# Work moved across the stage seams of a four-stage transformer kernel

## What was changed

- Four seams are touched. The weights of the router and hidden products are split in the local block, and TensorE runs the products of the first half of the tokens (`small_products(.., 0)`) at the end of it.
- In the routed block the expert weights are widened, turned and multiplied with the hidden rows for four tiles at a time; the tables of zero points are finished after the expert weights instead of before; six tiles instead of five are prepared for the rotary block; the first K and V projections run at its end.
- The rotary block starts with the rotation of K, and projects the next slot's K (into another bank) before the first scores.
- The first gate and up products run at the end of the rotary block, in a new order of tiles and halves, and the first four down products at the end of the gate/up block.

```diff
@@ local block
+                if s == NT:
+                    pool.wait_ge(g["la_high"], 1)
+                    pool.tensor_tensor(g["lal"][:, :, :], g["la_raw"], g["lah"][:, :, :].bitcast(F32), ALU.subtract)\
+                        .then_inc(g["la_low"], 1)
...
+            pe.wait_ge(turned_ready, 2 * NT)
+            small_products(pe, g, 0, 0)
+            small_products(pe, g, 1, 0)
...
+def small_products(pe, g, part, h):
+    er = NE * RANK
+    cols = slice(er, er + NE) if part == 0 else slice(0, er)
+    t = slice(h * HALF, (h + 1) * HALF)
+    pe.wait_ge(g["la_low"], 1)
+    pe.wait_ge(g["n1"]["xl_ready"], TPH * (h + 1))
+    three_passes(pe, g["ps"][0:cols.stop - cols.start, SMALL_BANK[part, h], :],
+                 lambda c: (g["lah"][:, c, cols], g["lal"][:, c, cols]),
+                 lambda c: (g["xh"][:, c, t], g["xl"][:, c, t]), DC).then_inc(g["small_done"], 1)
@@ routed block, VectorE
-            unpack_zeros(dve, g, link)
-            row_indices(dve, g, link)
+            unpack_zeros(dve, g, slice(0, 2 * GK), INTER)
             dve.wait_ge(lg_done, 1)
...
+            for h in range(NHALF):
+                tiles = slice(h * TPH, (h + 1) * TPH)
+                dve.tensor_scalar(wx[:, tiles, :].rearrange("p i (e r) -> p i e r", e=NE),
+                                  wa[:, tiles, :].unsqueeze(3).broadcast_to([P, TPH, NE, RANK]), LORA_SCALE, None, ALU.mult)\
                    .then_inc(wx_ready, 1)
...
+            def weighted_hidden(h):
+                dve.wait_ge(wxT_done, h + 1)
+                dve.wait_ge(small_ready, 2 * h + 2)
+                t = slice(h * HALF, (h + 1) * HALF)
+                dve.tensor_tensor(hwT[:, t], ps[:, WX, :], hT[:, t], ALU.mult).then_inc(hw_ready, 1)
...
+            link(unpack_zeros(dve, g, slice(DOWN_ROW, DOWN_ROW + GD), D))
+            tables_of_zeros(dve, g)
+            weighted_hidden(0)
+            for i in range(NT):
+                add(i)
+                if 0 <= i - 1 < LORA_ROWS:
+                    dve.wait_ge(rstd_ready, i)
+                    norm_rows(dve, g, n2, xn, i - 1)
+                if 0 <= i - 3 < LORA_ROWS:
+                    norm_low(dve, g, n2, XT2, i - 3)
+                if i == 1:
+                    weighted_hidden(1)
+                    row_indices(dve, g, link)
+            norm_low(dve, g, n2, XT2, LORA_ROWS - 1)
@@ routed block, TensorE
+            weights_turned(0)
+            base(4)
+            experts(0)
+            experts(1)
+            base(5)
+            weights_turned(1)
+            experts(2)
+            experts(3)
...
+            pe.wait_ge(cl_ready, DC)
+            project_context(pe, g, 0, ps[:, KV_BANKS[0], :], 0, WK).then_inc(g["proj_done"], 1)
+            rows_turned(4)
+            rows_turned(5)
+            pe.wait_ge(x_ready, 5)
+            project_context(pe, g, 1, ps[:, KV_BANKS[1], :], 0, WV).then_inc(g["vproj_done"], 1)
@@ rotary block, VectorE
-            norm_rows(dve, g, n, xn, EARLY)
-            norm_rows(dve, g, n, xn, EARLY + 1)
-            dve.wait_ge(loaded, 16 * (1 + 2 * BT))
+            dve.wait_ge(g["rope_landed"], 16)
             rotary(0, 0, 0)
...
@@ rotary block, TensorE
-            project(0, 0, 0)
-            norm_turn(pe, g, n, xn, XT, EARLY)
             project(0, 0, 1)
-            norm_turn(pe, g, n, xn, XT, EARLY + 1)
-            project_v(0, 0)
-            norm_turn(pe, g, n, xn, XT, EARLY + 2)
+            turn_v(0, 0)
+            norm_turn(pe, g, n, xn, XT, LORA_ROWS)
             project(0, 0, 2)
-            turn_v(0, 0)
+            norm_turn(pe, g, n, xn, XT, LORA_ROWS + 1)
             project(0, 0, 3)
             project(0, 0, 4)
+            project(0, 1, 0)
             pe.wait_ge(n["xl_ready"], NT)
             scores(0, 0)
...
+            pe.wait_ge(n3["xl_ready"], TPH)
+            pe.wait_ge(masked, STEPS2 * PAIRS)
+            pe.wait_ge(aT_ready, STEPS2 * PAIRS)
+            for m in range(2):
+                gate_up_products(pe, g, 0, 0, m)
@@ gate/up block
+GU_ORDER = [(0, 0), (1, 0), (0, 1), (1, 1)] + [(t, hf) for t in range(2, NTI) for hf in range(NHALF)]
...
+            pe.wait_ge(h_ready, GU_NUMBER[NTI - 2, 1] + 1)
+            pe.wait_ge(g["wdl_ready"], 1)
+            pe.wait_ge(g["hl_ready"], 1)
+            for i in FIRST_DOWN:
+                down_products(pe, g, 0, i)
```

More of the change, by code:

```diff
@@ L153, in build_program @@
                 g[name] = sbuf(first, name, [P, DC, TOK], F32R)
+            g["cs"] = sbuf(first, "cs", [P, 2, C])
+            for name in ("proj_done", "vproj_done", "rope_landed"):
+                g[name] = first.enter_context(nc.semaphore(name))
             for part in ("h", "l"):
@@ L881, in load_tables, with unpack_zeros, tables_of_zeros @@
     sp.dma_start(g["group"][:, 0, :].bitcast(I32), a["g_idx"]).then_inc(landed, 16)
-def unpack_zeros(dve, g, link):
-    zu, zq, table = g["zu"], g["zq"], g["table"]
-    down = slice(DOWN_ROW, DOWN_ROW + GD)
[L888 to L893, removed]
+def unpack_zeros(dve, g, rows, cols):
+    zu, zq = g["zu"], g["zq"]
+    dve.wait_ge(g["table_landed"], 16 * TABLE_LOADS)
+    for j in range(PACK):
+        last = dve.tensor_scalar(zu[rows, j:cols:PACK], zq[rows, 0:cols // PACK], BITS * j, 15,
+                                 ALU.logical_shift_right, ALU.bitwise_and)
+    return last
+def tables_of_zeros(dve, g):
+    zu, table = g["zu"], g["table"]
+    down = slice(DOWN_ROW, DOWN_ROW + GD)
     dve.tensor_scalar(table_rows(table)[:, :, 1, :], zu[0:2 * GK, :].rearrange("r (q n) -> r q n", q=QPIECES),
@@ L1028, in routed_lora @@
         wc = sb("wc", [P, NT, NE])
-        wx = sb("wx", [P, 2, ER])
-        hwT = sb("hwT", [P, 2, P])
+        wx = sb("wx", [P, NT, ER])
+        hwT = sb("hwT", [P, TOK])
         c_raw = sb("c_raw", [P, C_RING, HALF])
         ch, cl = g["ch"], g["cl"]
-        wb_raw, la_raw, lb, bb, iota = (g[name] for name in ("wb_raw", "la_raw", "lb", "bb", "iota"))
+        wb_raw, lb, bb, iota = (g[name] for name in ("wb_raw", "lb", "bb", "iota"))
         wh_ready = sem("wh_ready")
@@ L1117, in _ @@
             pool.wait_ge(gb_ready, 1)
-            pool.wait_ge(wx_ready, 1)
+            pool.wait_ge(wx_ready, NHALF)
             bias_added(0)
             bias_added(1)
-            for i in range(2, NT):
-                low_context(i)
[L1123 to L1127, removed]
+            low_context(2)
+            bias_added(2)
+            low_context(3)
+            bias_added(3)
+            scale_of_rows(0)
+            low_piece(pool, g, 0, 0, Q23)
+            scale_of_rows(1)
+            bias_added(4)
+            bias_added(5)
+            low_piece(pool, g, 0, 0, WV)
+            scale_of_rows(2)
+            bias_added(6)
+            scale_of_rows(3)
+            bias_added(7)
+            for i in range(4, NT):
+                low_context(i)
+                scale_of_rows(i)
             pool.wait_ge(g["tables_stored"], 33)
-            for i in range(EARLY, NT):
-                scale_of_rows(i)
         @block.scalar
@@ L1144, in high_context @@
                 act.activation(ch[:, c, h * HALF:(h + 1) * HALF], c_raw[:, u % C_RING, :], ACT.Copy).then_inc(ch_ready, 1)
[L1146 to L1152, removed]
+            router_out(0)
+            norm_high(act, g, n, XT, NT - 1)
+            hidden_out(0)
+            act.activation(wbh[:, :, :], wb_raw[:, :, :], ACT.Copy).then_inc(wh_ready, 1)
+            high_piece(act, g, 0, 0, WK)
+            router_out(1)
+            high_piece(act, g, 0, 0, Q01)
+            high_context(0)
+            hidden_out(1)
+            high_context(1)
             act.wait_ge(diff_ready, 1)
@@ L1155, in _ @@
             act.activation(gb[:, :], bb[:, :], ACT.Copy, scale=gate[:, 2:3]).then_inc(gb_ready, 1)
-            for u in range(NHALF, DC * NHALF):
+            for u in range(NHALF, 6):
                 high_context(u)
-            for i in range(EARLY):
-                if i < 2:
-                    high_piece(act, g, 0, 0, (Q23, WV)[i])
+            high_piece(act, g, 0, 0, Q23)
+            high_piece(act, g, 0, 0, WV)
+            for u in range(6, DC * NHALF):
+                high_context(u)
+            for i in range(LORA_ROWS):
                 act.wait_ge(out_done, i + 1)
@@ L1208, in _ @@
[L1208 to L1233, removed]
@@ new lines, in add @@
+            def add(j):
+                dve.wait_ge(out_done, j + 1)
+                dve.wait_ge(xb_ready, j + 1)
+                dve.scalar_tensor_tensor(x[:, j, :], ps[:, OUT[j % 5], :], gate[:, 2:3], x[:, j, :], ALU.mult, ALU.add)\
+                   .then_inc(x_ready, 1)
+                dve.wait_ge(x_ready, j + 1)
+                dve.bn_stats(g["stats"][:, j, :], x[:, j, :]).then_inc(sums_done, 1)
+                dve.wait_ge(sums_done, j + 1)
+                dve.bn_aggr(g["mv"][:, j, :], g["stats"][:, j, :]).then_inc(aggr_done, 1)
+                dve.wait_ge(aggr_done, j + 1)
```

(170 more changed lines are left out.)

100 lines of the change are left out of this document (44 added, 56 removed).

## The program it belongs to

```python
# 1 local:  windowed attention over channels (8 heads, window 16)
x = x + tanh(g_xattn[0]) * local_attention(layernorm(x), ctx)
# 2 routed: 8 experts of rank 16, the top two by router logits, on a dense base
logits = xf @ W_router.T; w = top-2 of softmax(logits), renormalised
h = einsum('td,erd->ter', xf, lora_A)
lora = einsum('ter,eor,te->to', h, lora_B, w) * 2.0
x = x + tanh(g_ffn[0]) * (xf @ W_base.T + b_base + lora)
# 3 rotary: 32 query heads, 8 key/value heads of 128, keys from ctx
x = x + tanh(g_xattn[1]) * (softmax(rope(xn @ wq) @ rope(ctx @ wk).T / sqrt(128) + mask) @ (ctx @ wv)) @ wo
# 4 feed-forward on 4-bit weights, inner width 1376
x = x + tanh(g_ffn[1]) * ((silu(xn @ Wgate) * (xn @ Wup)) @ Wdown)
```

## Where the time went without the edit

| | |
|---|---|
| device time, median of 3 runs | 1064.67 us (1064.43 to 1065.08) |
| the profiled execution's own time / its span | 1063.51 / 1061.7 us |
| TensorE matmul busy (PE) | 1005.7 us, 95% of the span |
| VectorE (DVE) busy | 682.2 us, 64% |
| GpSimd (POOL) busy | 548.8 us, 52% |
| ScalarE (ACT) busy | 438.9 us, 41% |
| mean granted TensorE clock | 0.982 |

### Profiler output for the unedited kernel

One profiled execution on the slowest core, in us unless ns is written; L12 is line 12 of the kernel. 1 busy time (PEld: TensorE's weight loads), 2 busy tenths in 40 slices (PEclk: granted clock), 3 DMA queues, 4 the chain that ended last, 5 costly groups with the idle time before them and its releaser, 6 DMA issues. The chain is left out here.

```text
span 1061.7 us, 13781 instructions
## 1 busy us (share of the span) xinstructions
PE 1005.7 (95%) x4712; PEld 727.4 (69%) x4712; DVE 682.2 (64%) x1091; ACT 438.9 (41%) x1263; POOL 548.8 (52%) x392
## 2 busy tenths in 40 slices
PE   5899999898789999999999999999999979999998
PEld 2444444455577777777777777777777747888787
DVE  7999999887667666766667677665556543222223
ACT  3344443341126445554455465444553632221121
POOL 4676777548257766676577677751342111222021
PEclk9899999989889999999999999999999999999999
DMA  8000000030214434343344354310120004210002
GB/s 284 1 1 1 1 1 1 0 95 20 76 57 130 142 91 127 117 130 104 100 131 130 125 176 158 108 58 21 50 60 1 1 25 143 59 40 15 1 1 79
DMA packets 60532, 75.93 MB, mean 72 GB/s; under 512 B 8012, under 2 KB 43636, under 8 KB 60456
## 3 DMA queue, kind: packets, MB, share of 16 engines
q1 hardware_dynamic: 56176, 57.75, 17.1%
q0 software_dynamic: 4144, 17.04, 5.3%
q10 hardware_dynamic: 144, 0.27, 0.1%
HBM read 64.37 MB, written 10.68 MB: 71 GB/s over the span
## 5 line engine op out<-in xcount | busy, mean ns | idle before, releaser
L839 PE MATMUL ps<-xh,wqh 128*128 128x512 f32 (+1 forms) x432 | 176.5, 409 | 6.6 <-PEq L1330 5.1
L841 PE MATMUL ps<-xh,wql 128*128 128x512 f32 (+1 forms) x432 | 170.2, 394 | 0.0
L840 PE MATMUL ps<-xl,wqh 128*128 128x512 f32 (+1 forms) x432 | 169.4, 392 | 0.0
L1472 POOL TENSOR_TENSOR shared<-shared 128x512 f32<-128x512 f32 x64 | 87.7, 1370 | 142.8 <-DVE shared L1633 142.1
L1548 ACT ACTIVATE c_xn<-c_xn,c_mn 128x64 f32<-128x64 f32 x256 | 85.9, 337 | 90.8 <-DVE c_mn L1647 90.8
L839 PE MATMUL ps<-woh,oh 128*128 128x512 f32 x256 | 103.4, 404 | 4.3 <-DVE ol L1659 4.3
L1631 DVE TENSOR_TENSOR shared<-ps,cs 128x512 f32<-128x512 f32 x80 | 55.3, 691 | 81.1 <-PE ps L841 77.1
L839 PEld LDWEIGHTS ps<-xh,wqh 128*128 128x128 f32 (+1 forms) x432 | 81.5, 189 | 31.7 <-issue 14.8
L840 PE MATMUL ps<-wol,oh 128*128 128x512 f32 x256 | 101.4, 396 | 0.0
L841 PE MATMUL ps<-woh,ol 128*128 128x512 f32 x256 | 101.4, 396 | 0.0
L408 POOL TENSOR_TENSOR r<-r 128x1024 f32<-128x1024 f32 x32 | 76.3, 2384 | 40.9 <-DVE r L644 40.1
(11 more groups left out here) (187 smaller groups left out, 2162.7 us busy)
## 6 DMA issues: line engine op xcount, KB each, us to landing
stage<-in_wq SPq DMA_DIRECT2D x16, 512.0 KB
stage<-in_wo SPq DMA_DIRECT2D x16, 512.0 KB
w_wide<-dq SPq DMA_DIRECT2D x32, 172.0 KB, 2.4
stage<-w_wide SPq DMA_DIRECT2D x20, 256.0 KB, 3.0
qraw<-in_gate_qweight SPq DMA_DIRECT2D x16, 172.0 KB
qraw<-in_up_qweight SPq DMA_DIRECT2D x16, 172.0 KB
qraw<-in_down_qweight SPq DMA_DIRECT2D x10, 256.0 KB
w_down<-dq SPq DMA_DIRECT2D x10, 256.0 KB, 2.1
```

What stands on the lines that cost most here:

```text
L839: pe.matmul(dst, lh, rh, start=(first and c == 0), stop=False)
L840: pe.matmul(dst, lh, rl, start=False, stop=False)
L841: last = pe.matmul(dst, ll, rh, start=False, stop=(final and c == chunks - 1))
L1472: pool.tensor_tensor(qT[:, h * TPH:(h + 1) * TPH, :, p - 1, :], turn(ra), turn(rb), ALU.add)\
```

## Forecast, written ahead of the run

The prediction took TensorE, busy for 95% of the span, to bound the kernel; gains of 2 + 15.5 + 4.5 = 22 us gave 1042.7 us, range 1036 to 1050.

## Timing with the edit

Run time went down by 1.6%.

The changed kernel takes 1049.03 us (median of 4 runs, 1047.05 to 1050.37) against 1064.67 us, so about 15.6 us or 1.5% less. Estimated from its runs and four runs of the kernel before taken beside them (1064.43 to 1069.34 us, median 1064.88), the ratio is 0.9844, 95% interval 0.9821 to 0.9866. The profiled execution took 1050.37 us, the longest of the four, with a span of 1048.6 us against 1061.7 us, so the two traces show 13.1 us of the gain.

The account below looks back on a forecast made before the run.

Parts of the forecast that it names:

- Routed to rotary: Start of rotary block: stretch to first scores 16 us instead of 26.5, plus next slot's K and clock, together 15.5 us gained.
- Local and routed: End of local block and routed block: small products fill TensorE's idle time, waits for weighted hidden rows shrink; about 2 us gained.
- The warning named beside the forecast: Routed block: tables stored later, loads queue behind, block ends some 25 us late, kernel 1068 us; chance of slower 0.03.
- Rotary to gate/up: Rotary block's end: 24 matmuls fill 5.14 us idle, low rows' 1.4 us wait goes, less slow clock; about 4.5 us gained.
- the seam to down: Gate/up block to down: 1.3 us there, the barrier stays, so no gain.

## Review

### Why the kernel became faster, and why by less than forecast

The forecast was 1042.7 us, a gain of 22 us, within 1036 to 1050 us; measured were 1049.03 us, a gain of 15.6 us, inside the range by 1 us only, with one of the four executions (1050.37 us) outside it. The direction and the main sources were right, one term had the wrong sign. By the two traces, which show 13.1 us of the gain, the local and routed blocks lost 7.4 us where 2 us of gain were forecast; the first part of the rotary block and its loop gave 9.6 + 5.0 us where 15.5 were forecast; everything behind it gave 5.9 us where 4.5 were forecast.

**What made the gain.** Products that were moved ahead of a block boundary, into time in which TensorE had been waiting. With the first K and V projections put back behind the boundary, the kernel took 1055.54 us, 6.5 more than the changed kernel; with the first gate and up products put back, 1057.16 us, 8.1 more. With the first half of the router and hidden products put back from the local into the routed block it took 1053.44 us, 4.4 more. If they add, the three come to 19.0 us, more than the net gain of 15.6: against them stands a loss in the routed block.

**Routed to rotary: right.** The prediction gave the stretch from the start of the rotary block to the first scores 16 us instead of 26.5; it took 16.8 (280.10 to 296.92 us). It expected 2.6 us more from the next slot's K and up to 2.5 us from the clock: the rotary loop gave 5.0 us, and from 300 to 305 us the granted clock was 1.00 instead of 0.50. K and V ran mostly in free time, as assumed: without them in the routed block the rotary block began at 280.38 us (at most 1.3 us earlier, when the later end of the local block in that execution is allowed for), and its first 5 us then ran at a granted clock of 0.50.

**Local and routed: the step that failed.** The prediction put a gain of 2 us on these two seams together, which would have started the rotary block at about 271 us. It started at 280.10 us, against 272.70 before: a loss of 7.4 us, and some 9 us off. (The K and V projections inside it account for at most 1.3 us of that, and another 1.3 us were lost before the end of the local block, where the granted clock was 0.66 for 5 us in this execution.) The turn of the last tile came 4.0 us later than before, 2.8 when these 1.3 us are taken off, about as forecast (2.5). The step that failed is the gain in the routed block: TensorE's waits for the weighted hidden rows, 5.5 us before, were to shrink because four tiles are multiplied at once, and they shrank only to 4.6 us, while everything behind them came later. The prediction has no term for what VectorE does between the expert weights and these rows. In the changed kernel the eight small operations that unpack the zero points stand there, directly ahead of the first weighted hidden rows, and beside GpSimd's bias additions they took 7.7 us. TensorE waited 4.6 us, VectorE's first addition of a finished tile started at 249.83 us instead of 243.00, the granted clock then fell to 0.53 between 245 and 250 us, and the loads of weights and context that follow the tables came late, so that GpSimd and VectorE were late with the tiles behind them.

**The cause is shown.** With GpSimd held back until the tables were finished, and nothing else changed, the same eight operations took 1.0 us, the wait of 4.6 us was gone, VectorE's first addition started at 242.80 us, and the kernel took 1044.97 us (1043.88 to 1046.26, against 1047.05 to 1050.37 for the changed kernel). With GpSimd's two weight pieces moved behind the scales of the rows as well, the rotary block began at 271.60 us and the kernel took 1041.66 us (ratio to the kernel before 0.9789, interval 0.9759 to 0.9819), close to the sum of the prediction; the runs of these two kernels overlap, so what the second step adds is shown by the trace (a start 1.8 us earlier) and not by the time. The order of VectorE's work alone was not the trouble: with the unpacking back in its old place the eight operations took 11.1 us, beside GpSimd operations of up to 4.59 us, and the kernel took 1046.29 us.

The Trainium skill, "SBUF — State Buffer", section "Who interferes with whom", says that GpSimd's one read and one write port are VectorE's second pair, and that when a VectorE instruction runs in a mode that uses both pairs, as `tensor_scalar` can, whichever of the two engines issues first holds the shared pair for the whole instruction while the other waits. The traces agree with such a wait, though they do not show the mode: one unpacking operation, a `tensor_scalar`, takes 0.22 us with GpSimd at rest and up to 1.36 us beside GpSimd operations of 1.3 us.

**The warning named beside the forecast**, that the tables of zeros would be stored later, hold up the loads behind them and end the routed block some 25 us late, was half right: the tables were stored at 246.97 us instead of 230.50 and the loads behind them came late, as it said. Its size was wrong, 25 us against a loss of 7.4 us.

**Rotary to gate/up: right, a little too small.** Forecast 4.5 us; the trace shows 5.9 us behind the rotary block, 0.9 of it at the seam to down (1.3 us of wait before, 0.4 after), for which the prediction had nothing. The wait of 5.1 us became one of 0.93, and in the changed kernel the clock was 1.00 from 865 to 873 us: with the products put back, 12 matmuls ran in the 5 us behind the wait, at a granted clock of 0.50, where 25 fit at 1.00. One detail was wrong: the 1.4 us wait for the low rows was to go, and stayed.

**Open:** the size of the part of the small products in the local block: put back they cost 4.4 us by time, while the rotary block, counted from the end of the local block, starts only 2.6 us later. No run takes back the rotation of K at the start of the rotary block, the next slot's K or the sixth prepared tile alone, so their shares are not shown.

### What to carry to other kernels

Work that is independent of the last tile belongs ahead of a block boundary: it fills the wait there, and at the seams into the rotary and the gate/up block the granted clock behind the seam was 1.00, against 0.50 with the products put back. At the seam into the routed block it still fell, to 0.66 between 220 and 225 us. When a chain on VectorE decides what comes next, look at GpSimd's row of the timeline for the same stretch before pricing the chain: here most of eight small operations took as long as one GpSimd operation each (a median of 1.33 us instead of 0.22) while GpSimd was busy. Then the cheaper cure may be a wait on GpSimd, not fewer operations on VectorE.

### What the runs showed of the hardware

Eight integer operations on 10 x 64 numbers took 10.9 us in the kernel before, 7.7 in the changed one, 11.1 when moved and 1.0 with GpSimd at rest: what GpSimd did beside them set their time, not their size. The VectorE operations that read one operand from PSUM did not stretch beside GpSimd in the changed kernel: the low rows took 0.68 to 0.69 us throughout the routed block, while the normalisation of a tile, which reads and writes SBUF alone, took 0.54 to 1.49 us there.
